# A six-block decoder on one core: convolution columns in another order, the residual added on TensorE, and shared weights split earlier

### What is the reference?

```python
# x, ctx: (8, 128, 256); in the second block k = v = ctx, q = x, 16 heads of 8 positions
def xattn(k, v, q, ssm_kernel, D, head_dim):        # k: (B, 128, 256)
    B, HD, L = k.shape
    H = HD // head_dim
    k_, v_, q_ = (t.reshape(B, H, head_dim, L) for t in (k, v, q))
    kv = einsum('bhil,bhjl->bijhl', k_, v_)
    y = irfft(rfft(kv, 2 * L) * rfft(ssm_kernel, 2 * L))[..., :L]    # causal convolution along L
    out = einsum('bijhl,bhil->bjhl', y + kv * D[None, None, None, :, None], q_)
    return out.transpose(0, 2, 1, 3).reshape(B, HD, L)

x = layernorm(x + attn(x, ...))
x = layernorm(x + xattn(ctx, ctx, x, ssm_kernel, D, 8))
# routed experts and a shared one: silu(x @ shared_gate.T) * (x @ shared_up.T) @ shared_down.T
x = layernorm(x + experts0(x, ...))
...
```

### What does the change do?

The 512 columns of a unit go from the order (lag i, query j, batch) to (batch, query j, lag i): in the products, in the bank, in the query tile and in the product tile `pr`. The fold then reads its 8 terms side by side, the query tile is written without a transposition, and GpSimd reads `ctxr` (whose batches stand side by side) in steps of 8 words. In the second norm TensorE adds X into the bank with an identity matrix, four banks are used in turn, VectorE takes the statistics and applies them from the bank, and the transpositions and low halves are interleaved with the batches. `shared_up` is loaded after the first norm into another part of the arena, so ScalarE and GpSimd split it while VectorE convolves; `shared_down` has a semaphore of its own. A Silu of one column stands ahead of the first copy of each round of experts. The other hunks renumber semaphore counts and move tiles.

```diff
--- before.py
+++ after.py
@@ -526,8 +526,8 @@
                 return kv[:, h, :, :]
             return kv_more[:, h - KVH, :, :] if h < H - KV_LAST else kv_last[:, h - (H - KV_LAST), :, :]
 
-        qc = [x[:, :, :].rearrange("p d t -> p (d t)").bitcast(F32).rearrange("p (t b) -> p t b", b=B) for x in (xTh, xTl)]
-        pr = conv("pr", [P, 4, CJ, CJ, B])
+        qc = [x[:, :, :].rearrange("p d t -> p (d t)").bitcast(F32).rearrange("p (b t) -> p b t", b=B) for x in (xTh, xTl)]
+        pr = conv("pr", [P, 4, B, CJ, CJ])
         acc = sb("acc", [P, B, D])
         convT = acc[:, :, :].rearrange("p b d -> p (b d)").rearrange("p (d b t) -> p d b t", d=DH, b=B)
 
@@ -551,9 +551,10 @@
 
             for d in range(DH):
                 c = ctxr[:, d, h * CJ:(h + 1) * CJ, :]
-                pool.tensor_tensor(products(h)[:, d, :].rearrange("p (i j b) -> p i j b", i=CJ, j=CJ),
-                                   c[:, :, None, :].broadcast_to([P, CJ, CJ, B]),
-                                   c[:, None, :, :].broadcast_to([P, CJ, CJ, B]), ALU.mult).then_inc(products_ready, 1)
+                rows = c.rearrange("p s b -> p b s")
+                pool.tensor_tensor(products(h)[:, d, :].rearrange("p (b j i) -> p b j i", b=B, j=CJ),
+                                   rows[:, :, :, None].broadcast_to([P, B, CJ, CJ]),
+                                   rows[:, :, None, :].broadcast_to([P, B, CJ, CJ]), ALU.mult).then_inc(products_ready, 1)
 
         def conv_filters_dve(dve, heads):
 
@@ -587,20 +588,23 @@
                 convolve(pe, u)
             pe.wait_ge(head_done, H)
             for b in range(B):
-                if b >= 2:
-                    pe.wait_ge(done.sum, n2.sum + b - 1)
+                if b >= 4:
+                    pe.wait_ge(done.x, n2.x + b - 3)
+                to = bank[2 + b % 4]
+                pe.matmul(to[:, 0:D], ident[:, :], X[:, b, :], start=True, stop=False)
                 for d in range(DH):
-                    mm = pe.transpose(bank[4 + b % 2][:, d * P:(d + 1) * P], convT[:, d, b, :], ident[:, :])
+                    mm = pe.matmul(to[:, d * P:(d + 1) * P], convT[:, d, b, :], ident[:, :], start=False, stop=(d == DH - 1))
                 mm.then_inc(conv_turned, 1)
-            for p in range(4):
-                norm_transpose(pe, n2, p)
+                if b >= 3 and b % 2:
+                    norm_transpose(pe, n2, b // 2 - 1)
+            norm_transpose(pe, n2, B // 2 - 1)
 
         def stage2_act(act):
 
             for p in range(4):
                 act.wait_ge(done.t, n1.t + p + 1)
                 for d in range(DH):
-                    move = act.activation(qc[d][:, :, 2 * p:2 * p + 2].rearrange("q t b -> q b t"),
+                    move = act.activation(qc[d][:, 2 * p:2 * p + 2, :],
                                           bank[6 + p % 2][:, d * 2 * P:(d + 1) * 2 * P].rearrange("q (b t) -> q b t", b=2), ACT.Copy)
                 move.then_inc(done.lo, 1)
             gate_act(act, e0)
@@ -617,7 +621,7 @@
             def fold(u):
                 h, d = u // 2, u % 2
                 dve.wait_ge(queried, u + 1)
-                move = dve.tensor_reduce(convT[:, d, :, h * CJ:(h + 1) * CJ], pr[:, u % 4, :, :, :].rearrange("p i j b -> p b j i"),
+                move = dve.tensor_reduce(convT[:, d, :, h * CJ:(h + 1) * CJ], pr[:, u % 4, :, :, :],
                                          AX.X, ALU.add)
                 if d:
                     move.then_inc(head_done, 1)
@@ -626,8 +630,8 @@
                 if u < 2 * H:
                     h, d = u // 2, u % 2
                     dve.wait_ge(convolved, u + 1)
-                    dve.tensor_tensor(pr[:, u % 4, :, :, :], bank[u % 4][:, :].rearrange("p (i j b) -> p i j b", i=CJ, j=CJ),
-                                      qc[d][:, h * CJ:(h + 1) * CJ, None, :].broadcast_to([P, CJ, CJ, B]),
+                    dve.tensor_tensor(pr[:, u % 4, :, :, :], bank[u % 4][:, :].rearrange("p (b j i) -> p b j i", b=B, j=CJ),
+                                      qc[d][:, :, None, h * CJ:(h + 1) * CJ].broadcast_to([P, B, CJ, CJ]),
                                       ALU.mult).then_inc(queried, 1)
                 if u:
                     fold(u - 1)
@@ -635,14 +639,18 @@
             for b in range(B + 1):
                 if b < B:
                     dve.wait_ge(conv_turned, b + 1)
-                    norm_sum(dve, chain, n2, b, bank[4 + b % 2][:, 0:D], 1.0)
+                    norm_stats(dve, chain, n2, b, bank[2 + b % 4][:, 0:D])
                 if b >= 1:
-                    norm_apply(dve, n2, b - 1)
-            for p in range(4):
+                    norm_apply(dve, n2, b - 1, bank[2 + (b - 1) % 4][:, 0:D])
+                if b >= 4 and b % 2 == 0:
+                    norm_lo(dve, n2, b // 2 - 2)
+            for p in range(3, 4):
                 norm_lo(dve, n2, p)
 
         def stage2_pool(pool, chain):
 
+            pool.wait_ge(weights_high, 2)
+            pool.tensor_tensor(sg_l[:, :, :], sg_f[:, :, :], sg_h[:, :, :], ALU.subtract).then_inc(weights_low, 1)
             for b in range(B):
                 norm_rstd(pool, chain, n2, b)
 
@@ -655,6 +663,7 @@
         tokens = sb("tokens", [P, B])
         empty_row = sb("empty_row", [P, 1])
         kth = sb("kth", [P, 8])
+        warm = sb("warm", [P, 1])
         waits_taken = sem("waits_taken")
         tables3_in = sem("tables3_in")
         tables3_half = sem("tables3_half")
@@ -1031,6 +1040,7 @@
                 if beside is not None:
                     beside(act, turn, it, j, more)
 
+            act.activation(warm[:, :], minus_half[:, 0:1], ACT.Silu)
             for x in range(2):
                 copy_tile(r * m.NT, x)
             silu(r * m.NT, 0)
@@ -1192,9 +1202,11 @@
         shared = Region(0, arena2)
         SW = 352
         SB = SW - 2 * P
-        sg_f = shared("sg_f", [P, DH, 2 * SW])
-        sg_h = shared("sg_h", [P, DH, 2 * SW], F16)
-        sg_l = shared("sg_l", [P, DH, 2 * SW], F16)
+        halves = Region(6144)
+        sg_f = halves("sg_f", [P, DH, 2 * SW])
+        sg_h = halves("sg_h", [P, DH, 2 * SW], F16)
+        sg_l = halves("sg_l", [P, DH, 2 * SW], F16)
+        shared_down_in = sem("shared_down_in")
         sd_f = shared("sd_f", [P, 3, D])
         sact = shared("sact", [P, 2, SW])
         shid = shared("shid", [P, 2, SW])
@@ -1210,7 +1222,7 @@
         y_ready = sem("y_ready")
         shared_came_down = sem("shared_came_down")
         acc_ready = sem("acc_ready")
-        n3 = Norm(3, 2, 1)
+        n3 = Norm(3, 1, 1)
 
         def gate_act(act, m):
             act.wait_ge(m.s["gate_in"], 16)
@@ -1231,11 +1243,11 @@
             sp.sem_inc(acc_ready, 1)
             sp.wait_ge(done.x, n1.x + B)
             gate_sp(sp, e0)
+            sp.dma_start(sg_f[:, :, :], ins["shared_up"].rearrange("(d p) n -> p d n", p=P)).then_inc(weights_in, 16)
             sp.wait_ge(head_done, H)
             sp.dma_start(before_f[:, :], ins["c_before"]).then_inc(tables3_in, 16)
-            sp.dma_start(sg_f[:, :, :], ins["shared_up"].rearrange("(d p) n -> p d n", p=P)).then_inc(weights_in, 16)
-            sp.dma_start(sd_f[:, 0:2, :], ins["shared_down"][0:2 * P, :].rearrange("(t p) n -> p t n", p=P)).then_inc(weights_in, 16)
-            sp.dma_start(sd_f[0:SB, 2, :], ins["shared_down"][2 * P:SW, :]).then_inc(weights_in, 16)
+            sp.dma_start(sd_f[:, 0:2, :], ins["shared_down"][0:2 * P, :].rearrange("(t p) n -> p t n", p=P)).then_inc(shared_down_in, 16)
+            sp.dma_start(sd_f[0:SB, 2, :], ins["shared_down"][2 * P:SW, :]).then_inc(shared_down_in, 16)
             rows_sp(sp, e0, n2)
             tags_sp(sp, e0)
             stage5_loads_sp(sp)
@@ -1248,7 +1260,7 @@
 
         def shared_high_act(act):
 
-            act.wait_ge(weights_in, 16 + 48)
+            act.wait_ge(weights_in, 16 + 16)
             act.activation(sg_h[:, :, :], sg_f[:, :, :], ACT.Copy, scale=WS).then_inc(weights_high, 1)
             act.wait_ge(weights_high, 1)
             act.activation(sg_f[:, :, :], sg_f[:, :, :], ACT.Copy, scale=WS).then_inc(weights_high, 1)
@@ -1381,6 +1393,7 @@
 
             def shared_down(n, at, lane):
                 pe.wait_ge(shared_copied, n)
+                pe.wait_ge(shared_down_in, 32)
                 for t in range(3):
                     size = P if t < 2 else SB
                     mm = pe.matmul(bank[at][:, 0:D], shidT[0:size, lane, t, :], sd_f[0:size, t, :], start=(t == 0), stop=(t == 2))
@@ -1411,8 +1424,6 @@
 
         def stage3_pool(pool, chain):
 
-            pool.wait_ge(weights_high, 2)
-            pool.tensor_tensor(sg_l[:, :, :], sg_f[:, :, :], sg_h[:, :, :], ALU.subtract).then_inc(weights_low, 1)
             pool.wait_ge(rows_written, 16 * B)
             pool.wait_ge(e0.s["tags_written"], 16)
             pool.wait_ge(cleared, CLEARED)
@@ -1425,7 +1436,7 @@
         scored = Region(0, arena2)
         rqk = scored("rqk", [P, 2, DH, T])
```

(16 more changed lines are left out.)

### What does the profiler show before the change?

How to read it: one execution, slowest core, us unless ns; L and a number is a source line. 1 busy time by engine, 2 the same in 40 slices (tenths; PEclk the granted TensorE clock), 3 DMA queues, 4 the chain that set the end, 5 groups by cost and what they waited for, 6 DMA issues and landing times. The chain is left out here.

```text
span 627.1 us, 10002 instructions
## 1 busy us (share of the span) xinstructions
PE 456.5 (73%) x3020; PEld 350.1 (56%) x3020; DVE 355.0 (57%) x1008; ACT 147.6 (24%) x372; POOL 315.4 (50%) x369
## 2 busy tenths in 40 slices
PE   4999989844129999999989678967404776877182
PEld 1666633314117889888878455655403765756172
DVE  4446769998942343433334446778794543444163
ACT  5331020013204333333323111134031332222000
POOL 7976400023037777777776233634004677777142
PEclk9999879965557999999999878998555998798597
DMA  8990000031485888888984690001051787674791
GB/s 294 359 371 5 5 0 1 0 99 43 145 221 143 262 264 261 250 250 248 276 252 146 210 297 3 1 0 55 20 151 55 207 252 219 183 218 147 252 334 42
DMA packets 63108, 102.51 MB, mean 163 GB/s; under 512 B 9984, under 2 KB 43744, under 8 KB 62944
## 3 DMA queue, kind: packets, MB, share of 16 engines
q1 hardware_dynamic: 52576, 73.52, 38.1%
q0 software_dynamic: 10496, 28.56, 14.9%
HBM read 76.54 MB, written 25.51 MB: 163 GB/s over the span
## 5 line engine op out<-in xcount | busy, mean ns | idle before, releaser
L944 POOL DMA_INDIRECT arena<-token_rows,arena x104 | 101.1, 972 | 106.1 <-DVE arena L909 72.5
L950 POOL DMA_INDIRECT e_y_rows<-arena x104 | 102.8, 989 | 34.8 <-issue 29.3
L985 PE MATMUL bank<-arena 128*88 128x128 f32 (+1 forms) x832 | 116.1, 285 | 1.5 <-ACT arena L1016 1.4
L985 PEld LDWEIGHTS bank<-arena 128*88 128x88 f32 (+1 forms) x832 | 103.6, 169 | 2.5 <-ACT arena L1016 2.3
L993 PE MATMUL bank<-arena 88*128 88x256 f32 (+1 forms) x336 | 93.0, 390 | 5.3 <-DVE arena L1066 4.6
L193 POOL TENSOR_SCALAR veps<-mv 128x1 f32<-128x1 f32 x48 | 18.8, 392 | 134.8 <-DVE mv L188 134.7
L1065 DVE TENSOR_TENSOR arena<-arena 128x1 int32<-128x1 f32 x104 | 16.7, 160 | 96.1 <-PE bank L993 65.1
L1016 ACT ACTIVATE arena<-bank 128x256 f32<-128x256 f32 x104 | 40.0, 385 | 124.8 <-PE bank L974 124.7
L974 PE MATMUL bank<-ident,arena 128*128 128x128 f32 x208 | 43.1, 293 | 34.6 <-DMA arena<-token_rows,arena 34.5
L993 PEld LDWEIGHTS bank<-arena 88*128 88x128 f32 (+1 forms) x336 | 57.3, 196 | 10.3 <-issue 2.5
L974 PEld LDWEIGHTS bank<-ident,arena 128*128 128x128 f32 x208 | 29.7, 151 | 48.8 <-issue 24.0
(11 more groups left out here) (215 smaller groups left out, 734.8 us busy)
## 6 DMA issues: line engine op xcount, KB each, us to landing
arena<-in_up_dram SPq DMA_DIRECT2D x32, 352.0 KB
arena<-in_down_dram SPq DMA_DIRECT2D x32, 352.0 KB
e_y_rows<-acc SPq DMA_DIRECT2D x8, 1024.0 KB, 10.7
arena<-e_y_rows SPq DMA_DIRECT2D x8, 1024.0 KB, 11.8
arena<-e_y_rows SPq DMA_DIRECT2D x8, 768.0 KB, 9.5
arena<-in_up_dram SPq DMA_DIRECT2D x16, 384.0 KB
arena<-in_down_dram SPq DMA_DIRECT2D x16, 192.0 KB
arena<-in_filters_dram SPq DMA_DIRECT2D x1, 2048.0 KB, 12.4
```

The costliest lines, as they stand in the source:

```text
L944: pool.indirect_dma_start(out=m.xg[:, x % m.span, :], out_offset=None, in_=rows, in_offset=bass.IndirectOffsetOnAxis(ap=m.list[:, x:x + 1] ...
L950: pool.indirect_dma_start(out=m.y_rows, out_offset=bass.IndirectOffsetOnAxis(ap=m.home[:, x % SLOTS:x % SLOTS + 1], axis=0), in_=m.y[:, x ...
L985: mm = pe.matmul(bank[2 + x % 2][0:m.im, i * P:(i + 1) * P], m.ring_up[:, x % SLOTS, c0:c0 + m.im], m.xgT[:, x % 2, d, :], start=(d == 0), ...
```

### What were the times without the change?

| | us |
|---|---|
| median of 3 runs | 630.09 |
| the profiled execution, its own time | 628.96 |
| its span, in which the trace counts | 627.1 |
| first to last query multiplication with fold, VectorE | 83.24 to 133.6 |
| start of one unit to start of the next, VectorE, full TensorE clock | 1.58 |
| second norm, one batch to the next, VectorE | 1.31 |
| of this, the addition of X (L180) | 0.42 |
| ScalarE copying the turned X into the query tiles (L603) | 79.29 to 83.2 |
| first routed tile on TensorE (L974) | 188.22 |

### Faster or slower?

The kernel now needs 2.5% less time.

The changed kernel took 613.51 us (median of 4 runs, 612.18 to 616.52) against 629.28 us (4 runs) for the kernel before, measured beside it: a ratio of 0.9748, with a 95% interval of 0.9699 to 0.9797, so 15.8 us less. The profiled execution took 612.18 us, its span is 610.2 us (before: 628.96 and 627.1).

A forecast was written before the change was run, and what follows sets the result against it. The prediction took VectorE, never idle, to bound the convolution, with TensorE below its new step. Gains of about 18 us less 5 us for GpSimd's strided products gave 13 us net: 617 us, range 609 to 625.

The forecast's parts named there:

- 18 us of gains: Whole kernel: sum of gains from fold, query tiles, second norm with weight split, and dummy Silu, about 18 us.
- column order of the convolution: VectorE's fold in the convolution: 1055 ns falls to about 690 ns, 0.37 us from each of 32 units, 11.8 us.
- Query tiles: Convolution's query tiles, written without transposition: give back perhaps 1 us.
- TensorE, at 0.43 us a matmul and three for two units, stays below the new step of 1.2 us.: Convolution: TensorE's three matmuls of 0.43 us for two units stay below VectorE's new step of 1.2 us.
- Second norm and split: Second norm: step 1.31 to about 1.13 us, 1.5 us; with the earlier split, first MAX8 4.5 us nearer in all.
- GpSimd's strided products: GpSimd's products, reading one operand in 8-word steps: 0.4 us more each costs about 4 us, 0.5 costs 7.4; taken 5.
- The dummy Silu: Before the experts' rounds: hides a table load of 1.28 us, of which 1 us was on the path.
- The whole rest of the kernel being shifted: Everything after the changed stages: the net gain of 13 us carries through the whole rest of the kernel.

### Why was the prediction right in its sum, and which steps missed?

The forecast was 617 us (609 to 625), faster, from 18 us of gains less 5 us for GpSimd. The kernel took 613.51 us, 15.8 us less than before (ratio 0.9748, interval 0.9699 to 0.9797). TensorE's place in the convolution, GpSimd's price and the way in which the second norm got shorter were not as forecast.

**The main cause is the column order of the convolution.** With that order alone put back the kernel took 627.08 us, 13.6 us more than the changed kernel and only 0.4% less than the kernel before (interval 0.06% to 0.75%). Its core is the fold, the VectorE reduction over the 8 lags: with the terms 64 words apart it took 1055 ns for 512 columns, with them side by side 676 ns. The prediction read this from other reductions of the same trace (420 ns for 256 adjacent words, 1220 ns for 1,024) and put it at 690 ns and 11.8 us for 32 folds; the folds lost 12.1 us, and the stage went from 50.4 to 38.9 us. Right. The Trainium skill, SBUF — State Buffer, in the notes under Door 1, says that accesses within one 16-byte line go at full bandwidth and each crossing to a new line costs, four fp32 being the free stride; the trace agrees for a step of 64 words, with 1055 ns against 676 ns; where the free step ends no run here shows.

**Query tiles.** Forecast 1 us from writing them without a transposition. Each ScalarE copy fell from 0.63 to 0.68 us to 0.38 us, and from the first copy to the first query multiplication it took 2.71 us instead of 3.95 us; with the old order put back it took 3.95 us again. Right: 1.2 us.

**"TensorE, at 0.43 us a matmul and three for two units, stays below the new step of 1.2 us." Wrong.** 0.43 us is one of two records that a fp32 multiplication of 512 columns leaves in the trace; the multiplication takes 0.86 us, three of them for a head, which is two units, 2.58 us, and VectorE now needs 2.38 us. The chain of the changed kernel runs through TensorE for the whole convolution. When the fold was cut to a quarter of its terms, 0.27 us, the stage took 39.8 us and not less; with one of three multiplications left out as well it took 26.2 us. In the changed kernel's trace the miss cost the sum little, under 1 us (38.9 us against 32 steps of 1.19 us, 38.1 us): TensorE's 2.58 us lie only 8% above VectorE's 2.38 us, and four units are ready in advance. But now the stage follows TensorE's clock. With the old norm put back, and without the dummy Silu, the convolution's code was the same and the stage took 40.7 us, the granted clock being 0.59 and 0.68 from 82 to 86 us and not 1.00. The same dip in the kernel before (0.64, then 0.50 up to 90 us) left VectorE at its 1.58 us a unit.

**Second norm and split. Size right, way partly wrong.** Forecast was that the first MAX8 of the router comes 4.5 us nearer to the last fold; the traces show 20.4 us and 16.1 us, 4.3 us. A batch's step was to fall from 1.31 to 1.13 us and give 1.5 us. It is 1.0 to 1.1 us where only a batch stands. But two of the four low halves now stand between the batches, and one batch waits 0.52 us for TensorE; in these three places it is 1.6 us. So the last apply begins 12.06 us after the last fold, before 12.00 us. All of the gain lies behind it, 8.4 us before and 4.1 us now. 2.4 us of this is the last apply itself, 0.54 us for 2.92 us. The forecast gave this relief to the earlier split; the new norm brings it too, for with the late split the last apply stood beside GpSimd's 2.86 us subtraction and took 0.54 us, since it reads PSUM now. The rest is work that no longer stands at the end (two low halves instead of four, the transpositions of one pair instead of two), and TensorE's clock, which the forecast did not name: the granted clock was 0.50 from the last fold to the MAX8 in the kernel before and 1.00 in the changed one. With the weight split put late again the way took 17.6 us, with the old form of the norm 17.7 us.

The clock cannot be shared out among the edits. With the old column order alone put back, the same norm took 18.0 us: TensorE did nothing in the last 5 us of the folds (busy 0.00 us), its granted clock fell to 0.74 and then 0.58, near the lower of the two levels, 1.2 GHz. In the changed kernel it was busy for 3.18 of the last 5 us and had 1.00 in both stretches. Without the dummy Silu it was busy as long (3.03 us, at 1.00), and yet its clock was 0.66 in the first 5 us of the norm, which took 17.3 us. So of the 1.9 us between 18.0 and 16.1 us, 1.2 us also came up with no edit in this stretch; that the early end of TensorE's work costs the rest is not shown.

**GpSimd's strided products. Direction right, size wrong: the 5 us were 0.4 us between the two traces.** The products now read one operand in steps of 8 words. They took 1304 ns instead of 1239 ns (medians; means 1390 for 1298 ns), 5 to 7% or 0.1 us more, not 0.4 or 0.5 us each. The first 24 grew by 2.0 us (32.47 for 30.50), within their slack, which shrank from 8.60 to 5.73 us; the last eight grew from 9.60 to 10.77 us, and the root of the mean squares behind them, for which VectorE waits, started 0.36 us later, as they had begun 0.85 us earlier. In the other traces with the new order the root began at 62.04 to 62.77 us, against 61.87 us before and 61.60 us with the old order put back, so the price is 0.2 to 1.2 us. What makes a VectorE reduction 56% longer was carried over to another engine without a row of that engine. The Trainium skill, GPSIMD Engine Reference, Performance pitfalls for Q7 kernels, gives for kernels on GpSimd's own cores about 2.9 cycles for an element instead of 1.9, 50% more, where a read steps by more than 8 bytes. The trace does not agree for this multiplication, which steps by 32 bytes in one of its operands and rose by 5 to 7%; the measurement decides.

**The dummy Silu.** A Silu of one column, ahead of the first copy of a routed tile, was to take 1 us of a load of ScalarE's function table off the path. Without it, the first up projection starts 2.50 us after the first turned tile instead of 1.22 us: 1.28 us, one table load, in the trace. Right. The timing of that kernel (616.2 us) has an interval too wide to show it.

**"The whole rest of the kernel being shifted": nearly.** By the first up projection the changed trace is 19.8 us ahead, at the end 16.9 us; 2.9 us are given back in code that did not change. Of these, 1.6 us lie between the last score multiplication of the fifth block and the last MAX8 of the second router: 14.7 us before, 16.3 us after, where the router's 32 records on TensorE took 6.33 us instead of 5.15 us at a granted clock of 0.50 instead of 0.56. In the other kernels this stretch took 16.5 us with the old column order, 16.4 us with the old norm, 16.1 us with the late split and 15.2 us without the dummy Silu. It differs by more than 1 us where no edit touches it. Whether the change makes the long form likelier is open; one trace of the kernel before cannot say.

So the sum came out near because errors offset each other. The forecast was 13 us net; the trace gained 19.8 us up to the first up projection, where 4 to 5 us of GpSimd's cost were not paid and the start of the convolution came 1.4 us earlier than the copies explain (2.6 us less 1.2 us), and it gave 2.9 us back later. In five executions of the same code up to there the convolution started at 80.5 to 80.65 us four times, at a granted clock of 1.00 from 70 to 76 us, and once at 82.9 us, at 0.73. The kernel before had 0.76 there, so this part goes with the clock and not with an edit. That the time fell within 4 us of the forecast is in part luck.

### What carries over to other kernels?

Lay out what a VectorE reduction sums side by side, even if the writers then step: here the reduction takes a third less time (676 for 1055 ns), and the writer on GpSimd 5 to 7% more. Before counting on a faster engine, price the next one in line in whole operations, since a fp32 matmul may be two records, and look at the chain of the new kernel for a changed owner. Where TensorE sets the pace, compare its granted clock before comparing two traces: the same convolution took 38.9 us at 1.00 and 40.7 us where the clock was 0.59 or 0.68 for 4 us at its start, and the same norm 16.1 and 17.3 us.

### What was not expected of the hardware?

- A step of 64 words in a reduction costs VectorE 56% (1055 against 676 ns for 512 fp32 words); a step of 8 words in one operand of a multiplication costs GpSimd 5% (medians 1304 against 1239 ns; 7% by the means).
- Beside GpSimd's subtraction of 1,408 columns (2.85 us, from 145.53 us) an apply from SBUF to SBUF took 2.92 us (from 145.60 us) instead of 0.38 us. An apply from PSUM to SBUF beside it took 0.54 us, and the multiplications from PSUM and even the folds, from SBUF to SBUF, beside it kept their 0.68 us each.
- An apply that reads PSUM takes 0.51 to 0.54 us instead of 0.38 us from SBUF, which gives back part of the addition (0.42 us) that left VectorE.
